# One key unit of the first scan moved from the last round to ahead of the rounds

## The edit

A third unit is made ahead of the rounds, right behind the second early one, so each round's units carry a number one higher, and round 7 has none. The number of units, their work and their order stay. On ScalarE the decay of round 1's first state now stands between the outputs of the second and the third early unit. On TensorE the third early unit's keys and sums stand ahead of the first `y_sum`.

```diff
-        U_EARLY = 2
-        assert U_FIRST + 1 == U_EARLY + 2 * TC - 2
+        U_EARLY = 3
+        ROUND_UNITS = (1, 2, 2, 2, 2, 2, 2, 0)
+        assert len(ROUND_UNITS) == TC and U_FIRST + 1 == U_EARLY + sum(ROUND_UNITS)
 
         def round_units(r):
 
-            first = U_EARLY + max(0, 2 * r - 1)
-            return range(first, first + (1 if r in (0, TC - 1) else 2))
+            first = U_EARLY + sum(ROUND_UNITS[:r])
+            return range(first, first + ROUND_UNITS[r])
...
             tern(w_sums, 2)
-            for n in range(1, U_EARLY):
+            first_out(1)
+            for h in range(GH):
+                first_sums_out(1, h)
+            decay(0, 1, 0)
+            for n in range(2, U_EARLY):
                 first_out(n)
                 for h in range(GH):
                     first_sums_out(n, h)
-            decay(0, 1, 0)
 
             for r in range(TC):
                 units = round_units(r)
                 if 0 < r < TC - 2:
                     tern(w_sums, r + 2)
-                first_out(units[0])
+                for n in units[:1]:
+                    first_out(n)
                 for i in range(GH):
                     if r + 1 < TC and not r == i == 0:
                         decay(0, r + 1, i)
-                    first_sums_out(units[0], i)
+                    for n in units[:1]:
+                        first_sums_out(n, i)
...
             for h in range(GH):
                 first_sums(1, h)
+            for n in range(2, U_EARLY):
+                for h in range(GH):
+                    first_k(n, h)
+                for h in range(GH):
+                    first_sums(n, h)
             for r in range(TC):
                 units = round_units(r)
                 if r == 0:
                     y_sum(r, 0)
-                for h in range(GH):
-                    first_k(units[0], h)
+                for n in units[:1]:
+                    for h in range(GH):
+                        first_k(n, h)
                 if r:
                     y_sum(r, 0)
-                first_sums(units[0], 0)
+                for n in units[:1]:
+                    first_sums(n, 0)
                 y_sum(r, 1)
-                first_sums(units[0], 1)
+                for n in units[:1]:
+                    first_sums(n, 1)
```

## The computation

```python
x = x + ssm(ctx_1024, layernorm(x), ...)           # block 1: selective scan over the context
x = x + bitlinear_ffn(layernorm(x), w1, w2)        # block 2: ternary weights
x = x + cross_attention(layernorm(x), ctx_1024, Wq, Wk, Wv, Wo, gq, gk)   # block 3
x = x + moe(layernorm(x), ...)                     # block 4

# block 1, for each of 16 states n, over time t
state = state * exp(delta_t * A) + (delta_t * u_t) * B_t
y_t   = sum_n state[n] * C_t[n]
y     = (y + D * u) * silu(z)                      # z = layernorm(x)
# block 3, the keys
k = rmsnorm((ctx @ Wk).reshape(B, Skv, H, D), gk)
```

## The kernel as it stood

| what | value |
|---|---|
| measured time, median of 3 | 1838.44 us (1832.32 to 1838.83) |
| profiled execution, its time | 1834.13 us |
| its span in the profile | 1832.5 us |
| busy over the span: PE, DVE, ACT | 93%, 65%, 59% |
| first scan's rounds, from the first product with B to `gate_y` | 44.90 to 212.23 us |
| waits of DVE for PE in 40 to 218 us, at a product with B (L1582) | 2.4 us, once |
| wait of DVE for PE at `gate_y` (L1662) | 8.1 us, once |

### One profiled run, no edit

The page is one execution under the profiler, slowest core; times in us unless marked ns, Lnnn a source line. Parts: engine busy times, 40 slices in busy tenths (PEclk is TensorE's granted clock), DMA queues, the critical chain, the costliest instruction groups (busy, mean ns, idle before and its releaser), DMA issues.

```text
span 1832.5 us, 25366 instructions
## 1 busy us (share of the span) xinstructions
PE 1711.9 (93%) x8049; PEld 1066.6 (58%) x8082; DVE 1193.7 (65%) x1533; ACT 1089.4 (59%) x2450; POOL 259.1 (14%) x250
## 2 busy tenths in 40 slices
PE   6888888999999899999998999999998999988998
PEld 3333346667664466767645676775565667644553
DVE  5999779887776798777678987776533010124542
ACT  6777467766664776665657676664544555545450
POOL 0003201100010020000101100010022010205670
PEclk8899999999999999999999999999999999999999
DMA  7355313323221223233122322324014332332635
GB/s 237 100 172 172 104 43 88 96 86 86 80 87 63 93 70 94 78 89 100 54 92 70 87 86 82 95 80 161 35 46 120 76 69 69 78 76 73 157 126 174
DMA packets 111807, 176.20 MB, mean 96 GB/s; under 512 B 11952, under 2 KB 62896, under 8 KB 111216
## 3 DMA queue, kind: packets, MB, share of 16 engines
q1 hardware_dynamic: 96688, 157.30, 28.1%
q0 software_dynamic: 14224, 16.28, 4.2%
q10 hardware_dynamic: 816, 1.57, 0.3%
HBM read 146.39 MB, written 35.02 MB: 99 GB/s over the span
## 4 chain that ended last, share of the span: by engine, by line
PE 77%; ACT 8%; DVE 7%; issue 4%; POOL 2%; DMA 2%; ACTq 0%; SPq 0%; DVEq 0%; POOLq 0%
PE ps L2059 24%; PE pp L2059 18%; PE px L2059 17%; PE pd L2059 6%; PE po L2059 6%; PE pp L2479 1%; ACT arena L1055 1%; ACT hbuf L1343 1%; DVE fsc L1759 1%; DVE arena L1590 1%; DMA ctx_att<-in_ctxT 1%; DVE ln_st L1611 1%; PE po L2450 1%; PE pd L2450 1%; POOL ln_r L856 1%
## 5 line engine op out<-in xcount | busy, mean ns | idle before, releaser
L1590 DVE TENSOR_TENSOR_SCAN arena<-arena 128x512 f32<-128x512 f32 x256 | 292.3, 1203 | 0.7
L1343 ACT ACTIVATE hbuf<-ps,shift,rms_k 128x512 f32<-128x512 f32 x256 | 198.5, 777 | 123.7 <-PE ps L2059 116.1
L2059 PE MATMUL ps<-qkT_rows 128*128 128x512 f32 x512 | 251.0, 601 | 6.7 <-ACT hbuf L1343 2.8
L2059 PE MATMUL pp<-wq,xnT 128*128 128x256 f32 x1024 | 232.2, 381 | 0.0
L2059 PEld LDWEIGHTS pp<-wq,xnT 128*128 128x128 f32 x1024 | 190.9, 191 | 23.7
L862 POOL TENSOR_TENSOR rms<-ssv,minus_half 128x4 f32<-128x4 f32 x64 | 78.6, 1229 | 838.9 <-ACT ssv L1319 838.9
L1055 ACT ACTIVATE arena<-arena,a_neg 128x512 f32<-128x512 f32 x256 | 163.9, 724 | 2.0 <-DVE arena L1568 2.0
L2059 PEld LDWEIGHTS ps<-qkT_rows 128*128 128x128 f32 x512 | 82.1, 190 | 83.9 <-ACT hbuf L1343 58.1
L1582 DVE TENSOR_TENSOR arena<-arena,bc 128x2048 f32<-128x2048 f32 x56 | 126.3, 2286 | 6.4 <-issue 5.3
L2059 PE MATMUL px<-wo,oT 128*128 128x512 f32 x256 | 121.8, 596 | 6.0 <-issue 6.0
L1601 DVE TENSOR_TENSOR arena<-arena,bc 128x2048 f32<-128x2048 f32 x52 | 118.7, 2282 | 0.0
(11 more groups left out here) (368 smaller groups left out, 3055.0 us busy)
## 6 DMA issues: line engine op xcount, KB each, us to landing
bc<-bc_dram SPq DMA_DIRECT2D x56, 512.0 KB, 5.4
wo<-in_Wo SPq DMA_DIRECT2D x32, 512.0 KB, 3.6
wq<-in_Wq SPq DMA_DIRECT2D x32, 512.0 KB, 3.5
qkT_rows<-kt_dram SPq DMA_DIRECT2D x32, 512.0 KB, 4.5
hbuf<-in_w SPq DMA_DIRECT2D x8, 1024.0 KB, 9.0
wk<-in_Wk SPq DMA_DIRECT2D x25, 256.0 KB, 3.0
wv<-in_Wv SPq DMA_DIRECT2D x25, 256.0 KB, 2.8
kt_dram<-xnT SPq DMA_DIRECT2D x12, 512.0 KB, 3.5
```

The source lines that it names most:

```text
L1343: nc.scalar.activation(pT[:, h, k], ps[s_use % 2][:], ACT.Exp, bias=shift[:, 0:1], scale=rms_k[:, bass.ds(G * (GH * NT) + (h * NT + k), 1) ...
L1590: V.tensor_tensor_scan(hb[i][:, e], dA[i][:, e], hb[i][:, e], 0.0, ALU.mult, ALU.add).then_inc(scan_done[i], 1)
L2059: return nc.tensor.matmul(out, lhsT, rhs, start=first, stop=last, **kw)
```

## A guess before measuring

VectorE was taken to set the scan's pace, with only the very end TensorE's. A later start of 6.2 us less 1.3 gained at the end gave about +5 on 1838.4: 1843 us, range 1836 to 1849.

## Timing with the edit

About level: a run takes 0.32% more time than it did.

The changed kernel takes 1841.09 us (median of 20, 1838.55 to 1848.24), the kernel before in the same series 1835.01 us (median of 20, 1831.77 to 1839.86): a ratio of 1.0032, with a 95% interval of 1.0023 to 1.0042. It is slower by about 6 us, and by less than half a per cent. The profiled span went from 1832.5 to 1837.6 us.

What follows compares the result with a forecast made beforehand.

Steps and rivals of the forecast that it cites:

- The main cause: Start of the scan: a whole unit ahead of round 0's first sum makes VectorE's waiting product with B about 6.2 us later.
- Nothing made it up in the rounds: Rounds behind that product: nothing there has slack on VectorE, so the 6 us last to round 7.
- The way to a much slower kernel that the prediction named: Round by round, second sums come later than VectorE's next product with B; some 2 us in several rounds, about 1850 us.
- The end: Round 7 without its unit: sums end 3.0 us sooner, TensorE's slow matmuls after an idle take back about 1.7; gain 1.3 us.
- the unit's keys hold the first sum up: Round 7: the last unit's keys, 199.10 for 5.37 us, delay the first sum to 204.30, though its product ends at 201.93.
- The moved context loads are not felt by VectorE: Context loads in the rounds: moving them changes TensorE's gaps, which VectorE does not feel; no time was added for them.
- a term of 1.7 us: Round 7's first sum: after about 3 us of TensorE idle, its four matmuls take 3.68 us where 1.98 is usual.

## Afterwards

### Why the prediction was right in its sum, and where its reasons were not

**The main cause, as forecast.** The change put a whole key unit ahead of round 0's first sum on TensorE. VectorE, which sets the pace of the scan, already waited for round 0's second sum at round 1's second product with B; its wait went from 2.40 to 8.47 us, and this product from 74.49 to 80.66, 6.17 us later where 6.2 were forecast. Two runs show by their times that this is the cause. The kernel before with nothing but some 6 us of idle products put in that place took 1841.60 us against 1835.73 (1.0034, 1.0019 to 1.0049), as much as the change itself (1.0032, 1.0023 to 1.0042). The changed kernel with that unit put back into round 0, the last round still empty, took 1837.09 us against 1836.74 (1.0004, 0.9994 to 1.0014). Its one trace alone would not have shown this: there `gate_y`, the step behind the scan, started at 216.16 (212.23 before, 217.00 in the changed kernel), partly because TensorE stood at half the clock ahead of round 0 (granted clock 0.50 from 58 to 60 us, 1.00 before), which made that product 1.6 us late, and partly because of waits of VectorE in round 5.

**Nothing made it up in the rounds, as forecast.** Between that product and round 7's first product with C no wait of VectorE is over 0.21 us, so the delay was 6.17 us at 80 and still 6.15 us at 205. A wait in front of a chain that is busy throughout costs its full length. The way to a much slower kernel that the prediction named, later sums holding VectorE up in several rounds, did not come.

**The end agreed with the forecast, with luck in its size.** The forecast was that round 7, freed of its unit, gains 3.0 us, as its first sum no longer waits for the unit's keys, and loses 1.7 of them to TensorE's clock, so 1.3 us. In the changed kernel that sum did start when its product with C was done, after an idle of 4.01 us (about 3 were forecast), and its first four products took 3.58 us instead of 1.98. From round 7's first product with C to `gate_y` it measured 12.57 us before and 11.19 after, a gain of 1.38. But the step "the unit's keys hold the first sum up", and with it the 3.0 us, was read from one execution in which those keys ran at half the clock, 5.37 us. In the kernel before with idle products ahead of round 0's first sum the keys stand in the same place, ran 3.67 us, and started 1.13 us ahead of the product with C instead of 0.56; the first sum then started as promptly as in the changed kernel, and the same stretch took 10.35 us. With keys of 3.67 us the forecast's own sum would have been 3.0 - 1.7 - 1.7, about -0.4 us (an estimate from these durations).

Nor is `gate_y` the end of it. With the idle products ahead of round 0 the clock fell to half behind `gate_y`, and VectorE's first read of products of the FFN came 4.74 us later than before; in the changed kernel it came 4.77 us later. With the changed kernel's 4.01 us of idle filled by products that nothing reads, the first four products took 1.98 us and `gate_y` came 1.51 us sooner (215.49 against 217.00), but at that read 0.47 us were left (238.88 against 239.35). So what emptying round 7 is worth by itself hangs on where the clock falls, and stays open.

**"The moved context loads are not felt by VectorE"** held in the changed kernel, where VectorE was 6 us late. It is not shown for one that is on time. With the unit back in round 0 the load for the eleventh unit fell ahead of round 4's sums without that slack, and VectorE waited 1.02, 0.85 and 1.25 us in the round behind; with round 0's remaining unit behind its second sum instead, it waited 1.12 and 1.25 us, each some 12 us after TensorE had waited for a context. This may be why an emptied last round without the early unit was no gain either, where about 1.3 us had been expected of that run; no run moved the loads alone.

**The time.** About 5 us more were forecast, and 6 were measured (1841.09 against 1835.01). The forecast of 1843 us itself stood on the first three runs of the kernel before, whose median was 1838.44, 3.4 us above that of all 20. What stays open is the last microsecond: `gate_y` is 4.77 us late, the profiled span 5.1, the medians 6, and the interval of the ratio reaches from 4 to 8 us.

### What to carry to other kernels

Work that is moved out of the tail has to land where the engine is free and nobody waits behind it; the place in front of the first result that the pacing engine needs is the dearest one, since what is put there arrives whole at the end of the chain (here 6.15 of 6.17 us). Look first at the rows where the pacing engine already waits (here one, of 2.40 us): whatever is queued ahead of its releaser lengthens exactly that wait. And before an item is removed from the tail, ask whether it stands in a wait that is there anyway, whether its duration in the one trace at hand was at the full clock, and where the clock falls without it.

### What the runs showed of the hardware

The same unit's keys in round 7, behind the same three waits of TensorE (0.78, 0.58 and 0.57 us), took 5.37 us in the kernel before and 3.67 us in that kernel with idle products ahead of round 0's first sum. The granted clock was 0.61 from 200 to 204 us in the first, and 1.00 from 204 to 208 us in the second, where it came to 0.50 only from 220 to 222 us. So an idle or thin stretch does not fix where TensorE's clock falls from its upper level (2.4 GHz) to its lower (1.2 GHz), and a term of 1.7 us read from one profile can be there or not. The Trainium skill's page "TensorE: Matmul & The Clock Gate", Part 1, says that the chip's look at TensorE's activity runs freely and does not start with the kernel, so that the point of change shifts from run to run; these two executions, of kernels that differ only 140 us earlier, agree with that, 5.37 against 3.67 us.

Filling an idle of 4.01 us ahead of a dependent sum moved the half clock more than it removed it: 16 products of 128 columns without use (3.74 us) kept the granted clock at 1.00 there and brought the sum's end 1.5 us forward, but the clock then fell behind the sum (0.59 and 0.56 from 218 to 222 us), and 0.47 us were left at VectorE's first read of products of the FFN.
